# Vision tower on one core: compressed keys copied to partitions 0 to 63, key and value products on different halves of TensorE's rows

## The diff under test

The weights are laid out anew: `w_u` holds W_uq and W_uk in rows 0 to 63, and W_uv in rows 64 to 127 (twice, where zeros and W_uk were). A new ScalarE operation copies the compressed keys from partitions 64 to 127 of `cc` to partitions 0 to 63 of a new tile `ck`, once for each chunk, as the last operation of `act_compress`. The key products read `ck` and rows 0 to 63 of `w_u` and wait for that copy; the value products still read rows 64 to 127.

```diff
+        ck = carve(CH)
@@ keys, TensorE
                 pe.wait_ge(q_copied, c + 1)
+                pe.wait_ge(ck_moved, c + 1)
                 for m in range(2):
-                    mm = nc.tensor.matmul(ps[:, 6 + m, 0:CH], w_u[64:128, m * P:(m + 1) * P],
-                                          cc[64:128, :], start=True, stop=True)
+                    mm = nc.tensor.matmul(ps[:, 6 + m, 0:CH], w_u[0:64, D + m * P:D + (m + 1) * P],
+                                          ck[0:64, :], start=True, stop=True)
                 mm.then_inc(k_ps, 1)
@@ values, TensorE
-                                          w_u[64:128, D:2 * D], start=True, stop=True)
+                                          w_u[64:128, 0:D], start=True, stop=True)
@@ act_compress, ScalarE
                                      ACT.Copy).then_inc(ckv_rep, 1)
+                nc.scalar.activation(ck[0:64, :], cc[64:128, :], ACT.Copy).then_inc(ck_moved, 1)
@@ weights
-        "w_u": np.concatenate([np.concatenate([g["L1_attn_W_uq"], zero], axis=1),
-                               np.concatenate([g["L1_attn_W_uk"], g["L1_attn_W_uv"]], axis=1)]),
+        "w_u": np.concatenate([np.concatenate([g["L1_attn_W_uq"], g["L1_attn_W_uk"]], axis=1),
+                               np.concatenate([g["L1_attn_W_uv"], g["L1_attn_W_uv"]], axis=1)]),
```

More of the change, by code:

```diff
@@ L345, in build @@
         y_out = [sem("y_out0"), sem("y_out1")]
-        cc_ps, cc_copied, ckv_rep = sem("cc_ps"), sem("cc_copied"), sem("ckv_rep")
+        cc_ps, cc_copied, ck_moved, ckv_rep = sem("cc_ps"), sem("cc_copied"), sem("ck_moved"), sem("ckv_rep")
         q_ps, k_ps, q_copied, k_copied = sem("q_ps"), sem("k_ps"), sem("q_copied"), sem("k_copied")
@@ L2513 @@
         assert pieces[n].shape == (P, w), (n, pieces[n].shape)
-    zero = np.zeros((64, D), np.float32)
     dense = {
```

## The computation

```python
c_q = x @ W_dq                       # 256 -> 64
Q = (c_q @ W_uq).reshape(B, S, 16, 16)
c_kv = x @ W_dkv                     # 256 -> 64
K = (c_kv @ W_uk).reshape(B, S, 16, 16)
V = (c_kv @ W_uv).reshape(B, S, 16, 16)
scores = einsum('bqhd,bkhd->bhqk', Q, K) / sqrt(16)   # causal mask, softmax -> attn
out = einsum('bhqk,bkhd->bqhd', attn, V).reshape(B, S, 256) @ W_o
```

## The kernel as it stood

| | |
|---|---|
| time, median of 3 runs | 1064.86 us (1063.68 to 1068.71) |
| span of the profiled execution | 1058.0 us |
| mean granted TensorE clock, profiled execution | 0.933 |
| busy: PE, PEld, DVE, ACT, POOL | 86%, 55%, 63%, 47%, 28% |
| shares of the chain that ended last: PE, DVE, issue, ACT | 59%, 15%, 12%, 6% |

### Its profile

How to read it: one execution, slowest core, us unless ns; L and a number is a source line. 1 busy time by engine, 2 the same in 40 slices (tenths; PEclk the granted TensorE clock), 3 DMA queues, 4 the chain that set the end, 5 groups by cost and what they waited for, 6 DMA issues and landing times.

```text
span 1058.0 us, 17620 instructions
## 1 busy us (share of the span) xinstructions
PE 908.9 (86%) x5865; PEld 585.8 (55%) x5866; DVE 667.1 (63%) x1146; ACT 500.9 (47%) x946; POOL 292.9 (28%) x357
## 2 busy tenths in 40 slices
PE   7997487778787776888999999899999997589996
PEld 6773443333333331546777777667676674356664
DVE  2543887899999999544555445367777786423332
ACT  1226677888988983243222222334544433223332
POOL 4932712224333440000000000164444431512122
PEclk9999759999999999899999999979999998579999
DMA  6273579554222115633112210000000002523230
GB/s 247 100 260 125 197 250 264 161 141 101 58 56 58 39 38 227 288 160 95 47 48 60 64 59 0 0 2 1 1 2 0 1 2 109 196 78 93 64 89 29
DMA packets 96401, 100.67 MB, mean 95 GB/s; under 512 B 64334, under 2 KB 81615, under 8 KB 94672
## 3 DMA queue, kind: packets, MB, share of 16 engines
q1 hardware_dynamic: 93600, 92.52, 27.7%
q0 software_dynamic: 2736, 7.30, 1.9%
HBM read 73.12 MB, written 39.18 MB: 106 GB/s over the span
## 4 chain that ended last, share of the span: by engine, by line
PE 59%; DVE 15%; issue 12%; ACT 6%; DMA 4%; SPq 3%; POOL 0%; ACTq 0%; another core or an unknown queue 0%; DVEq 0%; POOLq 0%
PE ps L567 9%; PE ps L629 8%; DVE mem L2099 6%; PE ps L1565 5%; PE ps L1130 5%; PE ps L1581 4%; PE ps L1460 3%; PE ps L1394 3%; PE ps L1249 2%; DVE mem L2083 2%; SPq L909 2%; PE ps L1406 2%; ACT mem L1706 2%; PE ps L1416 1%; PE ps L1209 1%
## 5 line engine op out<-in xcount | busy, mean ns | idle before, releaser
L1087 POOL TENSOR_TENSOR mem<-mem 128x296 f32<-128x296 f32 x128 | 86.9, 714 | 353.9 <-ACT mem L1801 313.6
L1706 ACT ACTIVATE mem<-ps 128x512 f32<-128x512 f32 x288 | 155.2, 615 | 25.9 <-PE ps L1209 17.1
L1064 POOL TENSOR_SCALAR mem<-mem,sm 128x16 f32<-128x16 f32 x148 | 104.6, 729 | 178.1 <-PE ps L1249 178.1
L567 PE MATMUL ps<-mem 128*128 (+1 forms) x384 | 110.2, 416 | 0.6 <-DVE mem L540 0.6
L1209 PEld LDWEIGHTS ps<-mem 64*128 64x128 bf16 x1140 | 62.9, 99 | 84.6 <-ACT mem L1706 64.1
L1216 PE MATMUL ps<-mem 64*128 64x512 bf16 x296 | 65.3, 405 | 50.0 <-DVE mem L2099 22.6
L629 PE MATMUL ps<-mem 128*128 128x296 f32 x352 | 100.7, 416 | 2.6 <-DVE mem L693 2.6
L653 ACT ACTIVATE mem<-ps 128x296 f32<-128x296 f32 x88 | 36.8, 418 | 136.9 <-PE ps L567 136.9
L1209 PE MATMUL ps<-mem 64*128 64x128 bf16 x1140 | 92.8, 230 | 6.5 <-ACT mem L1706 6.2
L2083 DVE TENSOR_TENSOR mem<-mem 128x1024 f32<-128x1024 f32 x72 | 87.9, 1220 | 15.0 <-ACT mem L1706 15.0
L1249 PE MATMUL ps<-mem 128*32 128x512 f32 x592 | 86.6, 658 | 7.8 <-issue 3.1
(11 more groups left out here) (259 smaller groups left out, 1581.1 us busy)
## 6 DMA issues: line engine op xcount, KB each, us to landing
mem<-gates SPq DMA_DIRECT2D x7, 1184.0 KB, 6.1
mem<-in_w SPq DMA_DIRECT2D x2, 4096.0 KB, 16.2
slots<-mem SPq DMA_DIRECT2D x1, 6682.0 KB, 23.6
mem<-slots SPq DMA_DIRECT2D x26, 257.0 KB, 2.7
mem<-in_patches SPq DMA_DIRECT2D x7, 864.0 KB, 4.6
mem<-factor_rows SPq DMA_DIRECT2D x296, 16.0 KB, 1.8
mem<-factor_rows SPq DMA_DIRECT2D x37, 128.0 KB, 2.3
mem<-delta_rows SPq DMA_DIRECT2D x9, 512.0 KB, 4.5
```

The lines of the kernel that those rows point to most:

```text
L567: mm = nc.tensor.matmul(ps[:, bank, 0:CH], w[:, k, row0:row0 + P], xn[:, k, cols], start=(k == 0), stop=(k == HALVES - 1))
L1064: nc.gpsimd.tensor_scalar(c_win4[:, t % WINS * 2 + r, :, w0:w0 + 8].rearrange("p j (x i) -> p j x i", i=2)[:, :, :, i], c_all[:, r * 16:r ...
L1087: last = nc.gpsimd.tensor_tensor(kbd[p % 2][:, a, im, :, :], bc(kT[cj][:, a, t0:t0 + L], 1, 8), bc(mask, 2, L), ALU.mult)
L1706: nc.scalar.activation(decay_slots[b % 2][:, :, 4 * k:4 * k + 4], ps[:, ring_bank(at_), :].rearrange("p (e t) -> p t e", e=4), ACT.Exp).th ...
```

## Expected

TensorE was taken to bound the attention, busy 23.35 us of a steady chunk of about 24 us. From 1064.86 us, 5.6 us less for side-by-side products and 2.5 us more for the copy gave 1061.8 us, range 1058.5 to 1065.5.

## On the chip

Run time stayed within half a per cent, down by 0.41%.

| | before | after |
|---|---|---|
| median time, 15 runs each, taken together | 1063.68 us | 1059.47 us |
| lowest to highest | 1059.29 to 1069.01 us | 1056.26 to 1063.38 us |
| ratio, 95% interval | | 0.9959 [0.9941, 0.9977] |

The change made the kernel faster by 0.41% (0.23% to 0.59%), 4.4 us of 1063.68. It is a gain, and less than half a per cent at the middle of its interval.

A forecast was written before the change was run, and what follows sets the result against it.

The forecast's parts named there:

- a small gain: Whole kernel: 1064.86 us falls to 1061.8 us; within 0.5% chance 0.77, faster by over 0.5% 0.18, slower 0.05.
- key and value products will run side by side, 0.8 us less for each pair: TensorE's key and value products: 2.05 us falls to 1.26 us as for queries with values, seven times, 5.6 us.
- the copy delays TensorE in full, 0.42 us for six chunks: ScalarE, step 0: new copy ahead of the transposed probabilities' copy, which TensorE already awaits, costs 2.5 us in all.
- the first two chunks' copies fall into waits: ScalarE, new key copies of the first two chunks: they fall into waits and cost nothing.

## Review

### Why the prediction was right, and which of its sizes were off

The prediction was a small gain: 5.6 us from key and value products that run side by side, less 2.5 us for the copy that moves the keys, 3.1 us in all. Measured is a ratio of 0.9959 [0.9941, 0.9977], 4.4 us of 1063.68 us (2.4 to 6.3).

**The main cause.** In this kernel TensorE ran two products at once where they used different halves of its rows. Before, key products and the value products behind them both used rows 64 to 127, and 2.05 us passed from the first of them to the next kind of product. With the keys on rows 0 to 63 it is 1.19 us, in all seven chunks in which keys and values stand side by side, and TensorE's queue, busy for 22.58 of 23.67 us, sets the length of the chunk. A kernel in which only the value products were moved to the other half, without any copy or new tile, gave the same 1.19 us, and at the same time the queries and their value products, which then shared rows, went from 1.6 us (0.2 to 0.4 of it a wait for ScalarE) to 2.05 us. With the copy and its wait added to the kernel before, and no product using them, the 2.05 us stayed. So the rows are the cause and not the new tile or its wait. The Trainium skill says the same in "TensorE: Matmul & The Clock Gate", section "Why this matters for your kernels": products with few rows run concurrently if their operands start at partitions that put them on distinct row groups. This trace agrees, with first key and first value product starting 0.01 us apart.

**The step "key and value products will run side by side, 0.8 us less for each pair" had the right mechanism and a size a little too small.** It was read from the queries, which already ran beside value products in the kernel before. There the pair ended after 1.26 us. But the next product starts at 845.56 us, ahead of the end of the last key record at 845.63, and 0.86 us were gained: 6.0 us for seven pairs instead of 5.6.

**The step "the copy delays TensorE in full, 0.42 us for six chunks" had the right place and too large a size.** The copy takes 0.45 us, but the next ScalarE operation starts 0.36 us after it starts and lasts 0.65 instead of 0.68 us, so TensorE's wait grew by 0.33 us, from 0.42 to 0.75 us in the last of the six chunks. With the copy alone added to the kernel before, the chunk grew by the same 0.33 us, from 24.08 to 24.41. That is 2.0 us in all, not 2.5. With the copy put behind the urgent ScalarE operations of step 0, the chunk fell from 23.67 to 23.34 us, by the same 0.33 us, and the ratio to the kernel before was 0.9922 [0.9893, 0.9950].

**The step "the first two chunks' copies fall into waits" held.** In the first, the copy ran from 685.14 to 685.59 us, and the next ScalarE operation still waited for VectorE until 685.86. Behind the second, from 693.79 to 694.24 us, the next waited for VectorE until 697.90.

**One cost was missed.** With the shorter step 1 a VectorE sum falls fully under GpSimd's spreading of the keys. The sum takes 0.75 instead of 0.55 us, ScalarE waits for VectorE and TensorE for ScalarE, so the way to the next chunk's step 0 grows from 6.19 to 6.32 us. That is about 0.7 us over the attention. The longer sum, 0.73 to 0.77 us in the steady chunks, shows in every kernel with the short step 1, and is absent where the copy was added alone (0.51 to 0.54 us). No run took GpSimd's work away, so that overlap as the reason is read from the timeline and not tested.

The terms close by the chunk: 24.08 - 0.86 + 0.33 + 0.12 = 23.67 us, as measured. Over the attention: 6.0 - 2.0 - 0.7 = 3.3 us. The trace has 3.75 us, of which 0.4 are in the first step, where the granted clock was higher behind the first pair (0.69 against 0.62 on average to the end of the step), which the change is not shown to cause. That the 3.3 us lie so near the predicted 3.1 is in part luck: 0.4 us more gained and 0.5 us less paid for the copy stand against the 0.7 us that were missed. The whole time's 4.4 us holds that within its interval and cannot tell these small terms apart: with the copy alone added it gave 0.9989 [0.9958, 1.0019], although every steady chunk was 0.33 us longer.

### What to carry to other kernels

Products with at most 64 rows that stand side by side in TensorE's queue should lie on different halves of its rows, unless that puts another pair on one half, as moving the values did here; look for pairs that stand in two blocks in the timeline where another pair alternates, since the pair that already alternates gives the price beforehand. If a copy is needed to move the data, issue it where its engine waits and not ahead of a copy on which TensorE waits: here that was worth 2 of the 5.8 us by which the trace of the attention got shorter. A change of a few microseconds in a kernel of 1060 is judged by its repeating chunk, not by one execution's span.

### What the runs showed of the hardware

- Float32 products of 64 rows on different halves cost hardly more together than one kind alone: four key records with four value records hold TensorE for 1.19 us, counted from the first key record to the product behind both, while in the kernel before the first value record came 1.10 us behind the first of the four key records.
- Records of a later instruction start ahead of those of an earlier one. Both key products (four records) stand ahead of the value products in the program, yet the first value record starts at 844.38 us, ahead of the second key record at 844.72 us.
- Some ScalarE operations in a row overlap and some do not: the copy of 64x296 lasts 0.45 us and the next starts 0.36 us after it, but the threefold copy ahead of it lasts 0.95 us and that copy starts 0.97 us after it, though the program has no wait between the two. The Trainium skill, "ScalarE: Activation LUTs", section "What ACT_TABLE_LOAD costs", puts the overlap of such operations at about 0.093 us; the trace agrees for the first pair, with 0.09 us, and differs for the second, which has none.
- At a granted clock of 0.50 (1.2 GHz) the serial pair of queries and values took 3.98 us, and 2.05 us at full clock.
